# The first adjacency tile in four parts: where its load stands among the input tiles of the first projections

## What was changed

The one load of the adjacency tile ahead of input tile 4 is gone. Four loads, the parts of `ADJ_PARTS`, stand ahead of input tiles 18, 19, 20 and 21, one ahead of each. GpSimd waits for all four before it makes the bias.

```diff
@@ -207,7 +207,7 @@
-                pool.wait_ge(first_adj, 16)
+                pool.wait_ge(first_adj, 16 * len(ADJ_PARTS))
                 nc.gpsimd.tensor_scalar(out=adj[:, 0, 0:N], in0=adj[:, 0, 0:N], scalar1=BIG, scalar2=-BIG,
                                         op0=ALU.mult, op1=ALU.add).then_inc(first_bias, 1)
@@ -258,9 +258,12 @@
             for dst, src in prefetch:
                 sp.dma_start(dst, src).then_inc(prefetched, 16)
-            if ahead is not None:
-                sp.dma_start(adj[:, 0, 0:N], adj_rows[0:P, :]).then_inc(first_adj, 16)
-            pairs(sp, 4, T, late)
+            quarters = 0 if ahead is None else len(ADJ_PARTS)
+            pairs(sp, 4, T - quarters, late)
+            for n in range(quarters):
+                lo, width = ADJ_PARTS[n]
+                sp.dma_start(adj[:, 0, lo:lo + width], adj_rows[0:P, lo:lo + width]).then_inc(first_adj, 16)
+                late((T - quarters + n) // 2, (T - quarters + n) % 2)
             if ahead is not None:
```

## The computation

```python
keys    = einsum('nj,hjk->hnk', x, Wks)
queries = einsum('nj,hjk->hnk', x, Wqs)
values  = einsum('nj,hjk->hnk', x, Wvs)
atts = einsum('hqk,hmk->hqm', queries, keys) / sqrt(64)
atts = atts - 1e16 * (1.0 - maximum(adj, eye))
out  = einsum('hqm,hmk,hko->qo', softmax(atts), values, Wo)
x    = layernorm(x + out)
```

## Where the time went without the edit

| what | before |
|---|---|
| time, median of 3 runs | 2519.9 us (2518.26 to 2522.22) |
| the profiled execution | 2521.61 us, span of its trace 2519.8 us |
| TensorE (PE) busy, share of the span | 2411.4 us, 96% |
| VectorE (DVE), ScalarE (ACT), GpSimd (POOL) busy | 61%, 54%, 45% |
| DMA queue q1, share of 16 engines | 71.7% |
| granted TensorE clock, mean | 0.985 of full speed |
| an input tile of the first projections | 22 loads of 256 KB, median 2.6 us from issue to landing |
| the first adjacency tile, whole | 1 load of 1354 KB, 12.0 us from issue to landing |
| a part of a later adjacency tile | 63 loads of 384 KB, median 3.9 us |
| the four broadcast rows | 4 loads of 256 KB |

### One profiled run, no edit

How to read it: one execution, slowest core, us unless ns; L and a number is a source line. 1 busy time by engine, 2 the same in 40 slices (tenths; PEclk the granted TensorE clock), 3 DMA queues, 4 the chain that set the end, 5 groups by cost and what they waited for, 6 DMA issues and landing times. The chain is left out here.

```text
span 2519.8 us, 66825 instructions
## 1 busy us (share of the span) xinstructions
PE 2411.4 (96%) x24900; PEld 1546.0 (61%) x24900; DVE 1546.1 (61%) x3013; ACT 1364.4 (54%) x2036; POOL 1146.4 (45%) x969
## 2 busy tenths in 40 slices
PE   7998999999999999999799997999999999979998
PEld 6886777777777777777544443774444545434443
DVE  4447888988988988888542223555545566532222
ACT  3337888888888888888533222225343444323221
POOL 0006888888888888888501232001111112310323
PEclk9999999999999999999999998999999999989999
DMA  4228999999999999999543664215668779743564
GB/s 160 67 67 153 191 183 187 195 180 189 195 181 186 195 178 187 194 174 187 103 146 137 213 201 145 90 42 156 172 177 194 194 215 226 167 134 103 207 215 141
DMA packets 783211, 417.40 MB, mean 166 GB/s; under 512 B 691248, under 2 KB 717488, under 8 KB 773936
## 3 DMA queue, kind: packets, MB, share of 16 engines
q1 hardware_dynamic: 783024, 414.62, 71.7%
HBM read 203.55 MB, written 40.84 MB: 97 GB/s over the span
## 5 line engine op out<-in xcount | busy, mean ns | idle before, releaser
L826 DVE CUSTOM_DVE_ANT_0 att_scores<-att_slots,l_bias 128x1024 f32<-128x1024 f32 x528 | 575.9, 1091 | 31.7 <-POOL att_part_low L651 14.2
L651 POOL TENSOR_TENSOR att_part_low<-att_scores,att_part_high 128x1024 f16<-128x1024 f32 x352 | 575.1, 1653 | 11.3 <-ACT att_part_high L810 0.6
L771 ACT ACTIVATE att_scores<-att_scores,att_nmax 128x1024 f32<-128x1024 f32 x528 | 552.4, 1047 | 18.1 <-DVE att_lifted L837 15.8
L692 PE MATMUL att_slots<-l_kk,l_q 128*128 128x512 f16 x2112 | 464.5, 355 | 7.4 <-POOL att_scores L631 4.4
L1365 PE MATMUL a_ps<-l_y,a_adj 128*128 128x512 f16 x1936 | 421.5, 381 | 9.0 <-DVE a_adj L1379 4.7
L780 ACT ACTIVATE att_near_high<-att_ps_t 128x512 f16<-128x512 f32 x528 | 258.2, 524 | 151.6 <-PE att_ps_t L702 138.9
L845 DVE TENSOR_TENSOR att_near_low<-att_ps_t,att_near_high 128x512 f16<-128x512 f32 x528 | 316.4, 599 | 38.5 <-ACT att_near_high L780 36.4
L1365 PEld LDWEIGHTS a_ps<-l_y,a_adj 128*128 128x128 f16 x1936 | 190.0, 98 | 240.5 <-DVE a_adj L1379 5.2
L692 PEld LDWEIGHTS att_slots<-l_kk,l_q 128*128 128x128 f16 x2112 | 194.8, 98 | 163.8 <-DVE att_least L826 20.9
L1110 PE MATMUL edge_ps_o<-l_sup,edge_pt_high 128*128 128x512 f16 x968 | 289.3, 381 | 2.2 <-DMA edge_pt_low<-edge_part_low 2.2
L1350 ACT ACTIVATE a_adj<-l_adj 128x2816 f16<-128x2816 f32 x44 | 112.0, 2549 | 291.0 <-DMA l_adj<-in_adj_cols 270.6
(11 more groups left out here) (157 smaller groups left out, 3836.9 us busy)
## 6 DMA issues: line engine op xcount, KB each, us to landing
l_adj<-in_adj_cols SPq DMA_DIRECT2D x44, 1408.0 KB, 6.1
l_adj_tiles<-in_adj SPq DMA_DIRECT2D x22, 1354.0 KB, 6.0
l_bias<-in_adj SPq DMA_DIRECT2D x63, 384.0 KB, 3.9
p_x_in<-x SPq DMA_DIRECT2D x66, 256.0 KB, 2.6
l_q<-q_rows SPq DMA_DIRECT2D x44, 256.0 KB, 3.9
a_xres<-x SPq DMA_DIRECT2D x44, 256.0 KB, 2.9
p_x_in<-in_x_cols SPq DMA_DIRECT2D x22, 256.0 KB, 2.6
q_rows<-l0w_q_halves SPq DMA_DIRECT2D x22, 256.0 KB, 2.0
```

The lines of the kernel that those rows point to most:

```text
L651: nc.gpsimd.tensor_tensor(out=part[1][:, v, lo:lo + width], in0=sc[:, v, lo:lo + width], in1=part[0][:, v, lo:lo + width], op=ALU.subtract ...
L692: mm = nc.tensor.matmul(slots[:, slot, z:z + w], q[:, u, h % 2, a, h // 2, :], kk[:, h, lo + z:lo + z + w], start=a == 0, stop=a == 1)
L771: nc.scalar.activation(sc[:, v, lo:lo + width], sc[:, v, lo:lo + width], ACT.Exp, bias=nmax[:, v:v + 1], scale=-1.0).then_inc(exp_done, 1)
L826: nc.vector.tensor_tensor_reduce(out=sc[:, v, lo:lo + width], in0=slots[:, (NC * h + c) % 2, 0:width], in1=adj[:, u, lo:lo + width], scale ...
```

## A guess before measuring

The prediction took TensorE to bound the kernel where the change acts, and subtracted its one gap at input tile 4: 2519.9 - 3.1 = 2516.8 us, 8 times in 10 between 2513.0 and 2520.2.

## On the chip

The edit hardly moved the run time (-0.17%).

| | before | after |
|---|---|---|
| median of 20 runs each | 2521.23 us (2513.55 to 2525.54) | 2515.89 us (2511.54 to 2522.22) |
| ratio, 95% interval | 1 | 0.9983 (0.9976 to 0.9991) |
| the profiled execution | 2521.61 us, span 2519.8 us | 2515.82 us, span 2513.9 us |

The kernel became 0.17% faster: by the ratio 4.3 us, by its interval 2.3 to 6 us. The executions of one kernel scatter over about 10 us, so a difference of the two profiled spans (5.9 us) says little by itself; the rows inside the changed stretch say more.

The account below looks back on a forecast made before the run.

Parts of the forecast that it names:

- All of the gap lies on the path: At input tile 4: TensorE's whole 3.1 us gap counts in the kernel's time, since TensorE has nothing to catch up with later.
- Tile 4 comes 5 to 6 us sooner: Input tile 4's landing: about half of its 11.7 us goes; 3.1 us sooner is enough to close TensorE's gap.
- The estimate by bytes: Input tile 4's landing: 1280 KB with the tile itself instead of 2634, so about half of the 11.7 us goes.
- The late end has room: At the last input tiles: about 3.8 us of slack hold a 384 KB part; the bias stays off the path.
- perhaps 1 us: At the last input tile: what a part of 384 KB, sharing the DMA engines, adds to its 2.6 us landing.
- The strongest way to a slower kernel: Last four input tiles: parts delay each 9.1 us against 3.8 slack, ending near 2538 us; given little, slower by over 0.2%: 0.04.
- what the gap costs: TensorE's wait for VectorE's split of input tile 4: the sum's only term, 3.1 us saved, about 0.12%.

## Review

### Why the prediction held, and where it was thin

**The main cause.** Before, the first adjacency tile, 1354 KB, stood in SyncE's queue directly ahead of input tile 4, which landed 11.7 us after its issue; TensorE stood still for 3.1 us until that tile was split. With the adjacency tile gone from there, tile 4 lands after 6.4 us and TensorE has no gap. It is the place that counts: moved only to directly behind tile 4, still whole, the load leaves no gap either (2518.03 us against 2520.21), and cut in four at the old place it leaves 2.7 us of it (2520.1 against 2520.21). Measured from ScalarE's split of tile 2 to the start of the attention, the stretch is 173.8 us before and 170.5 us after, 3.3 us less. In five traces without the gap (the change twice, the tile whole ahead of tile 18 in two forms, the tile whole directly behind tile 4) the stretch is 170.5 or 170.6 us every time, whatever became of the load; in the traces with a gap it is longer by 2.0 to 4.6 us.

**"All of the gap lies on the path."** It does: a gap of 1.8 us made the stretch 2.0 us longer, one of 2.8 us 3.0, one of 3.1 us 3.3. The timings of the whole kernel agree, more roughly: the average ratio of the five without the gap is 0.9985, that of the three with a gap (parts at the old place, SyncE's last four input tiles as straight code with the load left early, and the tile loaded early and late both) 0.9996. The difference is 0.0011, or about 2.7 us of 2520, for gaps of 1.8 to 2.8 us; each of the ratios has an interval of about 0.0009 either way.

**"Tile 4 comes 5 to 6 us sooner."** It was split 5.9 us sooner, counted from the split of tile 2. Of that, 5.3 us are a shorter landing (6.4 us after the issue instead of 11.7), inside the 5 to 6 that the share of the bytes gave, and 0.6 us an earlier issue, since SyncE no longer issued the adjacency tile first. The estimate by bytes was good.

**"The late end has room."** It has, and more than was thought. With the parts the last input tile was issued at 166.0 and split at 172.3 us, and nobody waited. It landed after 3.3 us instead of 2.6, so the part ahead of it cost 0.7 us, where "perhaps 1 us" was said. The strongest way to a slower kernel was that the loads would delay the last input tiles. Even the whole 1354 KB ahead of tile 18 only made ScalarE wait 1.12 us, and TensorE not at all. With the parts the bias was ready 19.76 us before the attention began.

**The thin step: what the gap costs.** The sum had one term, 3.1 us for the length of the gap. The measured gain is 4.3 us with an interval of 2.3 to 6, which holds it; timed again, the same kernel gained 0.22% (0.14 to 0.31), or 3.5 to 7.8 us, which lies just above it. The stretch itself gained 3.3 us, so the term is right to 0.2 us for the profiled executions. That the forecast of 2516.8 us comes within 0.9 us of the measured 2515.89 is partly luck: it starts from 2519.9, the median of three runs, where twenty gave 2521.23, and from there the same term would have given 2518.1. Two things about the term weren't seen.

- The gap can cost more than its length. In the trace with the four parts at the old place, TensorE stood still for 2.7 us and was then granted half its clock, 0.50, from about 48.6 to 52 us. The stretch was 4.6 us longer than without a gap, 1.9 us more than the gap. In the profiled execution of the kernel before, with a gap of 3.1 us, the clock stayed at 1.00. One trace of five with a gap shows it, which would make some 0.4 us on average, an estimate from these five; how often it comes wasn't measured. The Trainium skill, "TensorE: Matmul & The Clock Gate", in "What's actually happening", names the same two levels, 1.2 and 2.4 GHz, with the lower one for an idle array; the trace agrees on the levels, with a granted clock of 0.50 and of 1.00.
- The gap wasn't the load's alone. VectorE's split of tile 4 took 1.63 us where it takes 0.68 otherwise, because GpSimd turned the adjacency tile into the bias at the same time (45.23 to 47.68 us). With GpSimd's bias put off and the load left where it was, the split took 0.69 us and the gap 1.8. The prediction took the gap as one piece and so priced this part rightly without seeing it. The order of the loads alone would still have closed the gap: with the load directly behind tile 4 it was gone. The Trainium skill, "SBUF — State Buffer", in "SBUF: two separate sides", says that a VectorE operation with two inputs in SBUF and a GpSimd operation hold a shared port one after the other, each for its whole instruction. This split has two such inputs, and the trace agrees but for 0.14 us: it ended 0.54 us after GpSimd's operation, where a split that began only then would have needed its whole 0.68. Where a split of VectorE had begun 0.25 us ahead of that operation, VectorE kept its 0.68 us and GpSimd took 2.75 us instead of 2.45.

**What stays open.** Whether something beyond the gap and its clock was gained. The attention after the change was 1055.9 and 1053.5 us long in two traces, before it 1058.5; over all traces it was 1052.9 to 1057.1 us with the load ahead of input tiles 18 to 21 (late) and 1057.0 to 1060.0 with it ahead of or behind tile 4 alone (early). That looks like 3 us for the late place. But two executions of the very same kernel differ by 2.4 us, and the whole load ahead of tile 18, with SyncE's loops kept, and the early load with SyncE's last four input tiles as straight code are alike at 1057.1 and 1057.0.

Two figures account for these lengths in all ten traces: TensorE's busy time in the attention (1030.8 to 1035.4 us) and its wait there for `att_far_low`, the halves that a DMA brings for the product with the values (9.0 to 13.0 us). What the two leave of the attention is 12.3 to 13.2 us everywhere. The 2.4 us between the two executions of the changed kernel are busy time (1033.9 and 1031.0), and the clock goes with it: near the end of the attention the one was granted 0.87 from 1220 to 1246 us, the other 1.00 from 1218 to 1244. The 2.6 us by which the change shortened the attention of the kernel before are the wait (13.0 before, 9.0 after), less 1.0 us of more busy time. That wait was 9.0 to 10.6 us in the five traces with a late load and 10.3 to 13.0 in the five with the early one alone, on average 9.6 and 11.8. This points to an effect of some 2 us, but the two groups touch, each kernel has one such trace (the change has two), and nothing here says why the place of the first load should shorten a wait through the whole attention.

The timings don't settle it either. The intervals of the late kernels' ratios (0.9978 to 0.9989) overlap that of the early one without a gap (0.9990, 0.9981 to 0.9999). The two timings of the change itself (0.9983 and 0.9978) are lower than the three of the other kernels without a gap (0.9987 to 0.9990), with intervals that overlap too. That SyncE's straight code isn't the cause was shown, with 1.0002 (0.9993 to 1.0011) for it alone. An effect of the late place is neither shown nor excluded.

### What to carry to other kernels

A prefetch that nobody needs for 150 us belongs behind the loads that are due next, not ahead of them; moving it one place back in the queue was enough, and neither cutting it nor moving it far gave more of this stretch. Look for a tile whose landing takes several times the median, and follow it to the idle time it makes on the engine that bounds the kernel: its length is the sure part of the gain. A late landing alone isn't enough. Input tile 2 landed 10.3 us after its issue in both kernels, 3 to 4 us before ScalarE split it, and cost nothing. For a difference of 0.1%, compare a stretch between two fixed points in the traces, which repeats to 0.1 us here, and not the time of the whole kernel, which scatters by some 10 us.

### What the runs showed of the hardware

A gap of 2.7 us in a busy TensorE was followed by some three microseconds at a granted clock of 0.50 in one execution, and a gap of 3.1 us by no such stretch in another. GpSimd's pass over 128x2708 elements stretched a VectorE operation that began during it from 0.68 to between 1.63 and 1.67 us, in each of the six traces where that happened; in the one trace where the VectorE operation had begun first, GpSimd's pass took 2.75 us instead of 2.45. And 1354 KB ahead of an input tile made it land 7.0 us after its issue where they stood alone, and 11.7 us after where four rows of 256 KB stood ahead too; an undisturbed tile takes 2.6.
